# Gate jobs of even periods in descending order, and scan sums stored in their order of completion

## What was changed

The gate jobs of even periods take their tiles of tokens in descending order, from the middle of the image to token 0; odd periods ascend as before. Loads of x, of the numbers of the normalization, of `sg`, and stores of the output follow that order. The pieces of sums are stored in the order 2, 3, 1, 4, 0, 5: pieces 2 and 3 at the end of step 10 and pieces 1 and 4 at the end of step 11 of the unit's own period, piece 0 in step 0 and piece 5 in step 1 of the next one. Before, it was 0 to 5 at steps 0, 0, 1, 2, 3, 4 of the next one. The waits count the row sums that are complete, and the wait ahead of the gate's `sg` load is for pieces 2, 1, 0 in place of 0, 1, 2.

```diff
+        def gate_tile(n, par, s):
+
+            if s < 0:
+                return gate_tile(n - 1, 1 - par, s + PER_UNIT)
+            if s >= PER_UNIT:
+                return gate_tile(n + 1, 1 - par, s - PER_UNIT)
+            turned = par == 0 and not (isinstance(n, int) and n >= UNITS)
+            return (n - 2) * PER_UNIT + (PER_UNIT - 1 - s if turned else s)
...
                 def store_sums(r):
 
-                    if r == 0:
-                        wait_alone(sp, s_ready, n)
                     lo, hi = PIECE * r, PIECE * (r + 1)
-                    sp.dma_start(s_d[s_image(n, par), 1 - par, :, lo:hi], slotf[1 - par][:, lo:hi]
-                                 ).then_inc(s_stored[r], 16)
+                    if r in (0, PIECES - 1):
+                        wait_alone(sp, rows_added, n * PER_UNIT)
+                        sp.dma_start(s_d[s_image(n, par), 1 - par, :, lo:hi], slotf[1 - par][:, lo:hi]
+                                     ).then_inc(s_stored[r], 16)
+                    else:
+                        wait_alone(sp, rows_added, n * PER_UNIT + (4 if r in (2, 3) else 8))
+                        sp.dma_start(s_d[(n - par) // 2, par, :, lo:hi], slotf[par][:, lo:hi]).then_inc(s_stored[r], 16)
...
-                storing = (scan or gate) and (not static or 1 <= n <= UNITS - 2)
+                storing = not static or 1 <= n <= UNITS - 2
+                storing_early = scan and (not static or n <= UNITS - 3)
...
                         if par == 0 and s in (0, 4, 8):
-                            wait_alone(sp, s_stored[s // 4], n * 16)
+                            wait_alone(sp, s_stored[2 - s // 4], n * 16)
                         wait_alone(sp, o_proj, before(g))
                         sp.dma_start(sg[:, :, :],
-                                     s_d[g_image(n, par)][:, :, bass.ds((s + par * PER_UNIT) * JOB, JOB)]
+                                     s_d[g_image(n, par)][:, :, bass.ds((s + PER_UNIT if par else PER_UNIT - 1 - s) * JOB, JOB)]
...
-                        load_xg(g, (s + 1) % 3)
-                    if storing and s < PIECES - 1:
-                        store_sums(s + 1)
+                        load_xg(gate_tile(n, par, s + 1), (s + 1) % 3)
+                    if storing and s == 1:
+                        store_sums(PIECES - 1)
                     if scan:
                         load_tab(1)
+                    if storing_early and s == PER_UNIT - 2:
+                        store_sums(2)
+                        store_sums(3)
+                    if storing_early and s == PER_UNIT - 1:
+                        store_sums(1)
+                        store_sums(4)
...
-                        pool.wait_ge(x_nums, finished(g))
-                        pool.tensor_copy(ln_gt[:, :], ln_ring[:, g % RING, :]).then_inc(ln_copied, 1)
+                        tile = gate_tile(n, par, s)
+                        pool.wait_ge(x_nums, finished(tile))
+                        pool.tensor_copy(ln_gt[:, :], ln_ring[:, tile % RING, :]).then_inc(ln_copied, 1)
```

More of the change, by code:

```diff
@@ L483, in step @@
                             wait_alone(sp, o_stored[(s + 1) % 3], ((n - 2) * (PER_UNIT // 3) + (s + 1) // 3) * 16)
-                        load_xg(g, (s + 1) % 3)
-                    if storing and s < PIECES - 1:
-                        store_sums(s + 1)
+                        load_xg(gate_tile(n, par, s + 1), (s + 1) % 3)
+                    if storing and s == 1:
+                        store_sums(PIECES - 1)
                     if scan:
                         load_tab(1)
+                    if storing_early and s == PER_UNIT - 2:
[4 more added lines that the diff above has]
+                        store_sums(4)
                 if gate and static and n == 2:
-                    load_xg(0, 0)
+                    load_xg(gate_tile(2, 0, 0), 0)
                 run_steps(sp, 0, True, step)
@@ L698, in copy_rows, with store_out @@
                                ACT.Copy).then_inc(ucol_ready, 1)
-            def store_out(g, r):
+            def store_out(g, tile, r):
                 wait_alone(act, o_added, finished(g))
-                act.dma_start(out_t[bass.ds(g, 1)].rearrange("o p i d -> (o p) i d"), xg[r][:, :, :]
+                act.dma_start(out_t[bass.ds(tile, 1)].rearrange("o p i d -> (o p) i d"), xg[r][:, :, :]
                               ).then_inc(o_stored[r], 16)
@@ L750, in step @@
                     if gate and not (static and n == 2 and fixed and s == 0):
-                        store_out(gg - 1, (s - 1) % 3)
+                        store_out(gg - 1, gate_tile(n, par, s - 1), (s - 1) % 3)
                     if gate:
@@ L806, in tail @@
                 evict_tail(0)
-                store_out(TAIL - 1, 2)
+                store_out(TAIL - 1, gate_tile(UNITS - 1, 1, PER_UNIT - 1), 2)
                 norm_tail(1)
```

## The computation

```python
mu = x.mean(-1); var = ((x - mu) ** 2).mean(-1)
h = (x - mu) * rsqrt(var + 1e-5) * ln_g + ln_b
x_in, gate = split(h @ w_in + b_in)             # 256 channels each
gate = sigmoid(gate)
u = silu(depthwise_conv_3x3(x_in) + conv_b)     # per image, per channel
def scan(s):                                    # along 9216 tokens, exponentially decaying
    return cumsum(s * b / a_pow) * a_pow * c + s * d
def bid(s): return 0.5 * (scan(s) + flip(scan(flip(s))))
y = 0.5 * (bid(rows of u) + bid(columns of u))  # the columns one on u transposed
out = x + (y * gate) @ w_out + b_out
```

## Where the time went without the edit

| what | value |
|---|---|
| time, median of 3 (range) | 3148.26 us (3147.64 to 3160.91) |
| time of the profiled execution | 3149.8 us |
| its span | 3148.0 us |
| VectorE (DVE) busy | 2748.3 us, 87% |
| TensorE (PE) matmul busy | 2808.3 us, 89% |
| ScalarE (ACT) busy | 1896.3 us, 60% |
| VectorE, busy tenths in the slices 11 to 37 of 40 | 9 in each |
| DMA, bytes, mean rate, highest rate of a slice | 765.23 MB, 243 GB/s, 309 GB/s |
| store of a piece of sums, 768 KB | 84 issues, median 7.7 us to landing |
| load of ratios `tab`, 384 KB | 386 issues, median 5.2 us to landing |
| load of sums `sg`, 384 KB | 168 issues, median 4.4 us to landing |

### Profiler output for the unedited kernel

The page is one execution under the profiler, slowest core; times in us unless marked ns, Lnnn a source line. Parts: engine busy times, 40 slices in busy tenths (PEclk is TensorE's granted clock), DMA queues, the critical chain, the costliest instruction groups (busy, mean ns, idle before and its releaser), DMA issues.

```text
span 3148.0 us, 53078 instructions
## 1 busy us (share of the span) xinstructions
PE 2808.3 (89%) x17480; PEld 1642.3 (52%) x17480; DVE 2748.3 (87%) x3224; ACT 1896.3 (60%) x3282; POOL 1143.1 (36%) x1157
## 2 busy tenths in 40 slices
PE   4688676799999999999999999999999988886599
PEld 2343233465655555555555555565555544444377
DVE  4513999999999999999999999999999999999833
ACT  4667354667575766667575767667675735353254
POOL 2322555534363636355333535343443410000000
PEclk8899888999999999999999999999999999999899
DMA  7776787898989898999979898899989897964521
GB/s 242 266 194 178 198 229 209 240 280 259 297 236 306 242 298 253 272 272 269 287 230 308 249 303 247 269 266 273 287 249 299 233 287 205 279 184 162 186 115 66
DMA packets 420324, 765.23 MB, mean 243 GB/s; under 512 B 42048, under 2 KB 282176, under 8 KB 420032
## 3 DMA queue, kind: packets, MB, share of 16 engines
q1 hardware_dynamic: 395840, 695.55, 76.3%
q10 hardware_dynamic: 24192, 66.07, 5.3%
HBM read 521.62 MB, written 239.86 MB: 242 GB/s over the span
## 4 chain that ended last, share of the span: by engine, by line
issue 28%; PE 27%; DVE 19%; POOL 18%; DMA 4%; ACT 3%; SPq 1%; ACTq 0%; POOLq 0%; DVEq 0%
PE ps_o L574 6%; PE ps_c L562 6%; POOL ln_x L839 6%; PE ps_x L541 5%; PE ps_g L541 5%; DVE hs L1029 4%; POOL lt L834 3%; POOL ln_x L841 3%; POOL lt L835 3%; DVE hs L992 2%; DVE hs L1011 2%; DVE slot L992 2%; DMA xg<-in_x_dram 1%; PE ps_x L535 1%; DVE slot L1011 1%
## 5 line engine op out<-in xcount | busy, mean ns | idle before, releaser
L562 PE MATMUL ps_c<-cb,wc 128*32 128x380 f32 (+1 forms) x9216 | 844.6, 502 | 22.3 <-ACT slot L684 22.1
L834 POOL TENSOR_SCALAR lt<-mv 128x3 f32<-128x3 f32 x192 | 200.6, 1045 | 1310.8 <-DVE mv L974 1310.8
L541 PE MATMUL ps_x<-xt_x,w_in_sb 128*128 128x384 f32 x1536 | 566.1, 513 | 55.9 <-ACT xt_x L728 55.9
L574 PE MATMUL ps_o<-w_out_sb,sg 128*128 128x256 f32 x2016 | 549.8, 405 | 0.0
L541 PE MATMUL ps_g<-xt_g,w_in_sb 128*128 128x384 f32 x1440 | 511.4, 498 | 18.1 <-ACT xt_g L721 16.8
L562 PEld LDWEIGHTS ps_c<-cb,wc 128*32 128x32 f32 x9216 | 267.2, 112 | 479.1 <-issue 430.4
L574 PEld LDWEIGHTS ps_o<-w_out_sb,sg 128*128 128x128 f32 x2016 | 439.6, 258 | 70.7 <-issue 29.5
L541 PEld LDWEIGHTS ps_x<-xt_x,w_in_sb 128*128 128x128 f32 x1536 | 285.9, 196 | 325.4 <-issue 115.4
L743 ACT ACTIVATE ps_g<-ps_g,more 128x384 f32<-128x384 f32 x336 | 172.8, 553 | 383.2 <-PE ps_g L541 383.2
L541 PEld LDWEIGHTS ps_g<-xt_g,w_in_sb 128*128 128x128 f32 x1440 | 259.6, 189 | 261.6 <-issue 93.1
L721 ACT ACTIVATE xt_g<-ps_g,cols 128x384 f32<-128x384 f32 x336 | 207.1, 667 | 301.8 <-PE ps_g L535 301.5
(11 more groups left out here) (107 smaller groups left out, 3965.6 us busy)
## 6 DMA issues: line engine op xcount, KB each, us to landing
tab<-ratio_scratch SPq DMA_DIRECT2D x386, 384.0 KB, 5.2
cb<-xin_scratch SPq DMA_DIRECT2D x768, 192.0 KB, 5.2
xin_scratch<-xs SPq DMA_DIRECT2D x192, 384.0 KB, 5.3
xa<-in_x_dram SPq DMA_DIRECT2D x182, 384.0 KB, 4.8
xg<-in_x_dram SPq DMA_DIRECT2D x181, 384.0 KB, 5.6
scan_scratch<-slot SPq DMA_DIRECT2D x84, 768.0 KB, 7.7
sg<-scan_scratch SPq DMA_DIRECT2D x168, 384.0 KB, 4.4
out_dram<-xg ACTq DMA_DIRECT2D x168, 384.0 KB, 5.1
```

The costliest lines, as they stand in the source:

```text
L541: ins = pe.matmul(ps_t[:, j, 0:JOB], w_in_sb[:, k, first + j * P:first + (j + 1) * P], src[:, k, :], start=(k == 0), stop=(k == KH - 1))
L562: ins = pe.matmul(acc[b][WIDE * g:WIDE * (g + 1), :, lo:hi], wc[:, j, g, dw + 1, b, :], cb[e][:, g, :, lo + dw:hi + dw], start=(dw == 0), ...
L574: ins = pe.matmul(o, parts[k].rearrange("c (p i) -> c i p", i=TILES)[:, t, :], w_out_sb[:, k, :], start=False, stop=(k == KH - 1))
L834: pool.tensor_scalar(lt[:, 0, :], mv[:, :, 1], 1.0, LN_EPS, ALU.mult, ALU.add).then_inc(ln_step, 1)
```

## Measured

Change in run time: +0.75%.

| what | before | after |
|---|---|---|
| time, median | 3148.74 us (13 runs) | 3174.13 us (13 runs) |
| ratio to before, 95% interval | | 1.0075 [1.0065, 1.0085] |
| span of the profiled execution | 3148.0 us | 3172.1 us |
| VectorE busy | 2748.3 us | 2748.8 us |
| VectorE idle, 700 to 2700 us | 59.1 us | 72.1 us |

A forecast was written before the change was run, and what follows sets the result against it. VectorE was taken to set the pace, so only its idling because of the sums' stores could be gained: 13 us removed, 3.5 returned, 1 or so more, called about 9, 3148 - 9 = 3139. Predicted 3140 us, between 3127 and 3156.

The forecast's parts named there:

- VectorE sets the pace, and only its idle time can be gained or lost: Repeating part: VectorE at nine tenths or more in every slice, idle about 59 us in 2000; TensorE and ScalarE wait for it.
- The stall at the start of even periods goes away: Start of even periods: 10.5 us of waits for the sums and 2.6 us for x removed, about 9 us net.
- waits for the tanh that would take the stall's place: Gate values still wait for ScalarE's tanh, 43.4 us over 60 waits, 0.7 us each; five of them return 3.5 us.
- 13 less 3.5 and 1 more: 13 us of removed waits, 3.5 us returned to tanh waits, 1 us or so more from TensorE's output projection; given as about 9.
- the 5 us for two pieces: Burst of stores: two pieces of 768 KB at the highest rate of a slice, 309 GB/s, take 5 us.
- The stall is one of all even periods: VectorE's idle time from the stores of the sums was placed at the start of even periods, without singling any out.
- the stall that was read: Piece 0 issued at 1289.46, load of the sums at 1295.47, 6 us later; VectorE idles 2.40 us for sums, 0.96 for x.
- Most of the burst of stores is absorbed, since the ratios are loaded well ahead: Four 768 KB pieces within about 1.5 steps; ratios loaded about a chunk pair ahead, waited for only 2.3 us, so mostly absorbed.
- The way to a slower kernel: Burst makes ratio loads late by 2 us in each of 14 periods, 28 us, less the 9 gained: 3167 us.
- The chance given to a slower kernel: Chance of the whole kernel being slower by over 0.5%: 0.09.

## Afterwards

### Why the prediction was wrong

The main cause: the stores of sums were bunched ahead of the turn from one period to the next. Four pieces of 768 KB go out two by two at the ends of steps 10 and 11, and the loads that the next period starts with land behind them. With all four bunched but the gate order left ascending, the kernel took 3193.44 us, 44 us more than the kernel before, which took 3149.59 us beside it; with only one of the four stored early, piece 2 at the end of step 10, and the gate descending it took 3131.56 us, 18 us less. The change is the sum of a gain of 17 to 19 us from the order and a loss of 43 to 45 us from the stores.

- *VectorE sets the pace, and only its idle time can be gained or lost.* Right: it was busy for 2748.3 us before and 2748.8 after, while the span grew by 24.1 us.
- *The stall at the start of even periods goes away.* Right in kind. The gain was put at 9 us and was about twice that: 19 us with the stores bunched (3193.44 ascending against 3174.13 descending), and 18 us between the kernel before and the one with a single early piece. The sum took 3.5 us off for waits for the tanh that would take the stall's place; from 700 to 2700 us these waits fell instead, from 43.4 to 41.1 us, with a single early piece, and the waits for the ratios, which it had not counted, fell from 2.3 us to none. It also took the 2000 us that it had read for the whole run, and its own terms, 13 less 3.5 and 1 more, give over 10 us and not 9. (The highest rate of a slice was 308 GB/s, not 309; the 5 us for two pieces stay.)
- *The stall is one of all even periods.* Too wide. Of the 10.5 us that VectorE waited for the sums before, 10.0 fell at the starts of periods 6, 8 and 10, and 0.5 at those of 4 and 14. These three are the turns back of the loop, where SyncE's queue stood 4.7 to 5.4 us ahead of the convolution's loads and issued the load of the sums 6.3 to 7.4 us into the period, against 3.4 to 4.7 in periods 4, 12 and 14. The wait for piece 0 and the turn back came together in the stall that was read.
- *Most of the burst of stores is absorbed, since the ratios are loaded well ahead.* This is the step that failed. It looked at one load only. The ratios were indeed never late: VectorE's wait for them went from 2.3 us to none. But other things have less slack. The gate's x for the next step reached ScalarE 1.3 to 1.9 us late at most turns, and as ScalarE works in order, the last transposed copy was late, for which VectorE waited 12.7 us in 2000. The store of piece 0, behind four others, held back the convolution's first eviction by 1.4 to 1.8 us in odd periods. And at the starts of periods 6, 8 and 10 TensorE stood 3.4 to 3.7 us, 0.8 to 1.4 before, and SyncE's queue 6.2 to 6.5 us, 4.7 to 5.4 before.
- *The way to a slower kernel: ratio loads late by 2 us in each of 14 periods, 3167 us.* That this price came close to the 3174 us is luck: its carrier was wrong, its loss of 28 us stood for one of 43 to 45, and its gain of 9 us for one of 17 to 19, so that the two errors in part cancel. The chance given to a slower kernel, 0.09, rested on the slack of the ratios alone.

Which pair costs what: with only the pair of step 10 (pieces 2 and 3) stored early the kernel took 3137.41 us, and VectorE's new wait was the one for the transposed copy, 12.0 us in 2000; with the pair of step 11 (pieces 1 and 4) and piece 2 alone at step 10 it took 3174.75 us, the copy was in time, and VectorE waited 22.9 us for the sums, against 2.9 with a single early piece. The second pair is the expensive one, because it stands directly ahead of the sums, x, piece 0 and the convolution's rows of the new period. One piece in its place instead of two gave 3146.2 us. Both pairs together cost no more than the second alone. The waits fit that: for the copy and the sums together VectorE waited 20.6 us with both pairs and 22.9 with the second alone, so that the wait for the copy seems to take the place of waiting for the sums behind it. As the second pair alone also had one more piece to store behind the turn, in step 2, this was not settled.

The stands of TensorE and of SyncE's queue at those three points belong to the loop's turn back: with the same stores and straight code in place of the loop both were gone and the kernel took 3160.62 us instead of 3174.13. Periods 6, 8 and 10 gave 9.0 us of this. The Trainium skill, "Runtime: NRT & Kernel Launch", section "Instruction fetch mechanics", says that a taken branch to code outside the buffered pages has to fetch its target by DMA first. The trace agrees, as TensorE's stands are at the turns back only and grow with the stores in flight. It also has the transfers of instructions. At each of the three turns the first matmul of the new pass came 2.7 to 2.9 us behind the start of a packet of 16 KB on the instruction queue q8, in the kernel before and in the one after. The packet itself took 0.9 to 1.3 us in both. What moved is its start: 2.8 to 3.1 us ahead of the period's start before, 0.5 to 0.6 after. Start of the packet at the turn into period 6 (first before, window 1286.0 to 1286.1 us, then after, window 1305.8 to 1305.9; the share is the packet's whole time over 16 engines and 0.1 us):

```profile
q8 instruction: 1, 0.02, 59.1%
```

```profile
q8 instruction: 1, 0.02, 63.0%
```

With the pair of step 11 alone, where x was in time for ScalarE at the turn, the packet started as late, 0.5 to 0.7 us ahead, so x being late is not what moves it. That the packet is TensorE's, and that it waited behind the stores and was not asked for later, is inferred. The Trainium skill, "DMA: Bandwidth & Descriptors", section "Issuing engines are not separate DMA queues", says that transfers of all issuers run on the same 16 engines and interleave. The trace agrees: from 1299 to 1312 us of the kernel after, two data queues side by side took 85.7% and 7.5% of the 16 engines' time, and the two instruction queues 1.1% and 0.8%.

### What to carry to other kernels

Freeing a buffer or a wait by storing earlier was worth it here for the one piece that somebody waits for; the others are better left spaced out, above all away from the place where one stage hands over to the next. When a burst is moved, list every load and store that is issued in the step behind it (15 us here) and compare the slack of each with the burst's length, not the slack of the one that feeds the busiest engine. An in-order engine that waits for a load passes the delay on to all that it makes, and a loop's turn back is a place where instructions themselves may be late. A stall read at one place should be looked for at its sisters: the one read here was large only where the loop turns back.

### What the runs showed of the hardware

A turn back of the loop left TensorE standing 0.8 to 1.4 us in the kernel before (0.60 of the DMA engines busy around the first of them), 2.3 to 3.5 us with one store of 768 KB at the end of step 11, 3.4 to 3.7 us with both pairs of the change (0.96 busy), and not at all in straight code. SyncE's queue stood 4.7 to 5.4 us before and 6.2 to 6.5 us with both pairs. And in the kernel after, TensorE's granted clock, given as a share of 2.4 GHz, fell behind each of its three stands. Windows around the start of period 6 (window, length, busy us of PE, granted clock, DMA share, GB/s):

```profile
1299.40:1305.00 5.60, 5.60 (x24) 1.00 1.05 405
1305.00:1310.00 5.00, 1.30 (x7) 0.77 0.78 283
1310.00:1315.20 5.20, 5.20 (x33) 0.57 1.02 296
1315.20:1322.00 6.80, 6.80 (x39) 1.00 1.00 368
```

After 3.70 us of standing still, TensorE ran from 1310.0 to 1315.2 us at a mean of 0.57, that is mostly at the lower of its levels, 1.2 GHz, and then at 2.4 GHz again; six transposes took 1.54 us instead of 0.87. At the same place before, after 0.81 us of idle time, the clock stayed at 1.00. It doesn't fall behind every stand of this length: with the pair of step 11 alone it fell behind the first, but behind the stand of 3.57 us at the start of period 8 it stayed at 1.00:

```profile
1654.00:1658.30 4.30, 0.73 (x4) 1.00 0.72 289
1658.30:1662.00 3.70, 3.69 (x37) 1.00 0.79 189
```
